# A threshold search between ScalarE and GpSimd: integer keys with a scale per round, one operation between two rounds

## The chip, the cores and the metric

The kernel runs on all 8 cores of one Trainium2 chip, one batch element per core, with no exchange between them. The time is the device time of the slowest core in microseconds. A core has five engines that run their own instruction streams and meet by semaphores: TensorE (PE in the profile; PEld is its weight load), VectorE (DVE), ScalarE (ACT), GpSimd (POOL) and SyncE (SP), which issues the transfers. POOLq, ACTq and DVEq are the engines' sequencers, where waits and drains stand.

## What is computed

Two layers of cross attention and feed-forward on x of 8 x 256 x 256 with a context of 8 x 1601 x 256. The change concerns the last of the four parts, a feed-forward with ternary weights that keeps, in each token's row of 1024 hidden values, only those at least as large as the 102nd largest:

```python
z = x_flat @ ternary_quant(W_syn).T + b_syn
k = max(1, int(N * (1.0 - TARGET_SPARSITY)))
topv, _ = jax.lax.top_k(z, k)
thresh = topv[:, -1:]
hidden = jnp.where(z >= thresh, jax.nn.relu(z), 0.0)
out = hidden @ ternary_quant(W_out).T + b_out
out = out.reshape(B, S, D)
return layernorm(x + out, gamma, beta)
```

N is 1024 and k is 102. Everything ahead of it (the self and cross attention of 8 groups with their projection, a mixing by eight summed factors, a linear attention) is left as it is.

## The kernel before

A core holds its 256 tokens as two tiles of 128, one token per partition. The order of the instructions on every engine is written out by hand, and each wait is a semaphore with a constant. After the attention the tail of the program has one chain from step to step: a layer norm, a small product, a residual, the next layer norm. TensorE makes z of tile 0 and then of tile 1 from the third layer norm's output, in the buffer pS; VectorE adds b_syn (`biased`) and leaves z in the space of pT_cross.

The two tiles then find their 102nd largest value in different ways, side by side.

- **Tile 1, on VectorE alone.** 13 times the eight largest of a row are found (L1595, MAX8) and struck out (L1598, MATCH_REPLACE8). Then `hidden(1, ...)` (L1582) makes the hidden values in two halves.
- **Tile 0, bit by bit.** A positive float's bit pattern grows with its value, so the threshold is built as a 31-bit pattern from the highest bit down. For the first SCALAR_BITS = 23 bits ScalarE counts: it applies Sign to (bound - z) over the 1024 values and accumulates the signs in `count` (L797), and GpSimd decides from the count whether the bit is set and writes the next `bound`. The 8 low bits are then VectorE's: it compares z with `bound`, accumulating the count (L1604), makes a step (L1173) and adds it to the low half of `bound` (L1608). `hidden(0, bound)` follows.

VectorE prepares ScalarE's operand in `zw`, which is the space of xp: z with its 8 low bits set to one (L1172 as a line, an OR on uint32), and signals `keys_ready`.

GpSimd's part is `bound_by_bits`. `bound` is an f32 column whose two uint16 halves are written apart. In each round four operations run: L478 makes the step from the count, L480 adds it to `found_next` into a half of `bound`, L489 adds the step to `found`, and L491 makes `found_next` for the next bit. The semaphore `bound_ready`, which frees ScalarE for the next round and in the end VectorE, is set by the drain behind L480 (L483 in the profile's sequencer rows); `counted` is set by ScalarE's drain (L798). Ahead of the search GpSimd makes the differences for the ternary weights of W_out (L457, `ternary_less`), and behind it two additions of 128x1024 (L464, `straight_through`), which read and write SBUF and set `wout_ready`, for which TensorE waits with the product of tile 1 (L1163). Both tiles end with that product, a layer norm with GpSimd's square roots (L419, L421), and the store.

While the search runs, TensorE has no work but some filling products (L972), written to keep it active: two behind each of VectorE's rounds on tile 1, and one behind each of the rounds 5, 6 and 7 of the 8 low bits.

Of the kernel before, what the change touches and what calls it, by code (L numbers as in the profile page):

```python
# [20 lines left out]
F16 = mybir.dt.float16  # L21
U16 = mybir.dt.uint16
U32 = mybir.dt.uint32
ALU = mybir.AluOpType
ACT = mybir.ActivationFunctionType
AX = mybir.AxisListType

CORES, P = 8, 128
# [21 lines left out]
N = 1024  # L50
TOPK = int(N * (1.0 - 0.9))
TOPK_ROUNDS = -(-TOPK // 8)
VALUE_BITS = 31
SCALAR_BITS = 23
# [52 lines left out]
def build(nc, x, ctx_t, mask, wg, wp, cols, rows, ident_in, gamma, beta, factors, w_small, wf, wsyn, wout, bv_rows, out):  # L107
    es = ExitStack()
    with es:
        def sb(name, shape, dt=F32):  # L110
            return es.enter_context(nc.sbuf_tensor(name, shape, dt))
# [4 lines left out]
        def sem(name):  # L116
            return es.enter_context(nc.semaphore(name))
# [117 lines left out]
        z = big[:, 16 * S:16 * S + ST * N].rearrange("p (s n) -> p s n", s=ST)  # L235
        zw = xp[:, :, 0:N]
# [2 lines left out]

        bound = sb("bound", [P, 1])  # L240
        bound_bits = bound[:].bitcast(U16)
        found, found_next = sb("found", [P, 1]), sb("found_next", [P, 1])
        count, step = sb("count", [P, 2]), sb("step", [P, 2])
        compared = [early[:, 24 * S:24 * S + N // 2].bitcast(BF16), pT_self[:].rearrange("p h t s -> p (h t s)")[:, 0:N // 2].bitcast(BF16)]
        yout = xn
# [43 lines left out]
        keys_ready, counted, bound_ready, round_done = sem("keys_ready"), sem("counted"), sem("bound_ready"), sem("round_done")  # L289
# [124 lines left out]
        def _(pool):  # L414
# [51 lines left out]

            def bound_by_bits():

                pool.memset(bound_bits[:, 0:1], 0)
                pool.memset(bound_bits[:, 1:2], 1 << 14)  # L470
                pool.memset(found[:], 0.0)
                pool.memset(found_next[:], 1 << 13)
                pool.drain().then_inc(bound_ready, 1)
                for n in range(SCALAR_BITS):
                    half, bit = divmod(VALUE_BITS - 1 - n, 16)

                    pool.wait_ge(counted, n + 1)
                    pool.tensor_scalar(step[:, 0:1], count[:, 0:1], N - 2 * TOPK + 1.0, 1 << bit, ALU.is_le, ALU.mult)  # L478
                    pool.drain()
                    pool.tensor_scalar(bound_bits[:, half:half + 1], step[:, 0:1], found_next[:], None, ALU.add)  # L480
                    if bit == 0:
                        pool.memset(bound_bits[:, 0:1], 1 << 15)
                    pool.drain().then_inc(bound_ready, 1)  # L483

                    if bit == 0:
                        pool.memset(found[:], 0.0)
                        pool.memset(found_next[:], 1 << 14)
                    else:
                        pool.tensor_tensor(found[:], found[:], step[:, 0:1], ALU.add)  # L489
                        pool.drain()  # L490
                        pool.tensor_scalar(found_next[:], found[:], (1 << bit) >> 2, None, ALU.add)  # L491
                    pool.drain()

            pool.memset(bd_sb[:], 0.0)
# [72 lines left out]
        def _(act):  # L567
# [135 lines left out]
            for c in range(4):  # L703
                act.wait_ge(s_full, seen.next(s_full))
                w = min(512, T - 512 * c)
                for o in range(KC):
                    i = act.activation(lkT[:, o, 512 * c:512 * c + w], pS[:, 2 * (c % 2) + o, 0:w], ACT.Identity,
                                       bias=col["bk"][:, o:o + 1], scale=lscale[:, 0:1])
# [85 lines left out]
            act.wait_ge(keys_ready, 1)  # L794
            for n in range(SCALAR_BITS):
                act.wait_ge(bound_ready, n + 1)
                act.activation(compared[0], zw[:, 0, :], ACT.Sign, bias=bound[:], scale=-1.0, accum_out=count[:, 0:1])  # L797
                act.drain().then_inc(counted, 1)  # L798
            for f in range(4):
                act.wait_ge(t_full[f % 2], seen.next(t_full[f % 2]))  # L800
# [366 lines left out]
        def _(dve):  # L1167
            seen = Seen()

            def ts(o, i, s1, op0, s2=None, op1=None):  # L1170
                if op1 is None:
                    return dve.tensor_scalar(o, i, s1, None, op0)  # L1172
                return dve.tensor_scalar(o, i, s1, s2, op0, op1)  # L1173
# [19 lines left out]
            def weight_root(p, sums):  # L1193
# [3 lines left out]
                dve.drain()  # L1197
                ts(wroot[:].bitcast(U32), wtop[:].bitcast(U32), 1, ALU.logical_shift_right)
                dve.drain()
                ts(wroot[:].bitcast(U32), wroot[:].bitcast(U32), HALF_BIAS, ALU.add)  # L1200
                dve.drain()
# [384 lines left out]


            biased(0)
            ts(zw[:, 0, :].bitcast(U32), z[:, 0, :].bitcast(U32), (1 << (VALUE_BITS - SCALAR_BITS)) - 1, ALU.bitwise_or)
            dve.drain().then_inc(keys_ready, 1)  # L1590

            biased(1)
# [7 lines left out]
            hidden(1, m8[:, (TOPK - 1) % 8:(TOPK - 1) % 8 + 1])  # L1600

            dve.wait_ge(bound_ready, SCALAR_BITS + 1)
            for bit in reversed(range(VALUE_BITS - SCALAR_BITS)):
                dve.tensor_scalar(compared[1], z[:, 0, :], bound[:], None, ALU.is_ge, ALU.add, accum_out=count[:, 1:2])  # L1604
                dve.drain()
                ts(step[:, 1:2], count[:, 1:2], TOPK - 0.5, ALU.is_lt, -float(1 << bit), ALU.mult)
                dve.drain().then_inc(round_done, 1)
                dve.scalar_tensor_tensor(out=bound_bits[:, 0:1], in0=bound_bits[:, 0:1], scalar=float((1 << bit) >> 1), in1=step[:, 1:2],  # L1608
                                         op0=ALU.add, op1=ALU.add)
                dve.drain()  # L1610
# [70 lines left out]
```

## Time and profile before

| | us |
|---|---|
| three runs shown | 639.41, 654.50, 655.84 (median 654.5) |
| profiled execution, its time | 639.03 |
| its slowest core, first to last instruction | 636.1 |
| busy in that span: TensorE | 538.0 (85%) |
| VectorE | 483.7 (76%) |
| ScalarE | 377.5 (59%) |
| GpSimd | 293.8 (46%) |

A line of the timeline gives the start in the span, the busy length, engine, line of the program, operation, output and inputs with their shapes, and in brackets how long the engine had been idle and what released it. Names of shared spaces stand for their users: pT_cross as an input of VectorE here is z, xp is `zw`. A comparison with an accumulated result shows as two operations, the second reads the accumulator.

### The profile page before, as it was taken

Reading aid. Unit: us, or ns where it says so; the run is one execution under the profiler, and the core shown is the slowest. Engines: PE = TensorE matmul, PEld = TensorE weight load, DVE = VectorE, ACT = ScalarE, POOL = GpSimd, SP = SyncE. Lnnn points to the kernel's source line nnn. Section 1 sums busy time; section 2 is a strip of 40 time slices with the busy share of each in tenths; the row PEclk is TensorE's granted clock in tenths of the full one; section 3 lists DMA queues with packets and bytes.
Section 4 is the critical chain, followed back from the end, with each engine's and each line's share of the span. In section 5 each row is a group of like instructions: output and inputs, shape, how many; then the busy total and the mean of one; then the engine's idle time right before and its main releaser. Section 6 shows DMA issues by size and latency. Waiting matters only on the chain.

```text
span 636.1 us, 10820 instructions; the slowest of 8 cores (627.6 to 636.1 us)
## 1 busy us (share of the span) xinstructions
PE 538.0 (85%) x3564; PEld 405.1 (64%) x3564; DVE 483.7 (76%) x1211; ACT 377.5 (59%) x714; POOL 293.8 (46%) x366
## 2 busy tenths in 40 slices
PE   0897989897999999899899999899899788877435
PEld 0365878565886787787777778678767757422122
DVE  2947583779889998998998999975867555589466
ACT  1392454667757767867767756756775565055510
POOL 2000145238547546645736827736646325334440
PEclk9995999999899999999999999999999898789869
DMA  8202020000300200200200000000730000000000
GB/s 219 85 2 100 2 98 3 2 1 1 101 1 2 100 1 2 100 1 2 94 8 1 35 2 1 30 6 0 241 133 1 0 2 0 0 1 1 1 1 16
DMA packets 5751, 22.15 MB, mean 35 GB/s; under 512 B 1216, under 2 KB 2368, under 8 KB 4288
## 3 DMA queue, kind: packets, MB, share of 16 engines
q1 hardware_dynamic: 5168, 20.88, 9.7%
q10 hardware_dynamic: 528, 0.59, 0.5%
q8 instruction: 28, 0.46, 0.3%
q14 instruction: 27, 0.22, 0.1%
HBM read 21.21 MB, written 0.26 MB: 34 GB/s over the span
## 4 chain that ended last, share of the span: by engine, by line
PE 36%; issue 27%; DVE 11%; POOLq 10%; DVEq 6%; ACT 5%; POOL 4%; DMA 1%; ACTq 1%; SPq 0%
PE pS L819 11%; PE pM L819 9%; PE pO L819 9%; PE pT L922 3%; DVEq L1275 2%; DVEq L1323 2%; DVE w16p L1250 2%; DMA ident<-ident_in 1%; DVE w16m L1250 1%; ACT nat L571 1%; POOLq L543 1%; POOLq L483 1%; DVE diag L1172 1%; DVE fm L1172 1%; DVE w16m L1172 1%
## 5 line engine op out<-in xcount | busy, mean ns | idle before, releaser
L819 PE MATMUL pO<-pT_cross,v 128*128 128x256 f32 (+3 forms) x442 | 96.1, 370 | 0.0
L819 PEld LDWEIGHTS pO<-pT_cross,v 128*128 128x128 f32 (+1 forms) x442 | 78.9, 194 | 8.6
L571 ACT ACTIVATE nat<-pM,gsp 128x256 f32<-128x256 f32 x82 | 36.2, 462 | 68.6 <-PE pM L819 66.6
L819 PE MATMUL pS<-kx,qk 128*128 128x512 f16 (+1 forms) x384 | 70.4, 333 | 2.2 <-ACT xp L633 1.2
L922 PE MATMUL pT<-ident,xp 128*128 128x128 f32 (+1 forms) x480 | 65.9, 277 | 5.3 <-ACT pT_cross L571 4.1
L633 ACT ACTIVATE xp<-pS,nmx,expscale 128x1601 f32<-128x1601 f32 x32 | 53.9, 1686 | 22.9 <-DVE nmx L1172 22.9
L1274 DVE TENSOR_REDUCE mx<-pS 128x1 f32<-128x1601 f32 x32 | 58.2, 1820 | 9.0 <-PE pS L819 8.4
L922 PEld LDWEIGHTS pT<-ident,xp 128*128 128x128 f32 (+1 forms) x480 | 55.1, 142 | 8.0 <-issue 4.9
L819 PEld LDWEIGHTS pS<-kx,qk 128*128 128x128 f16 x384 | 35.1, 98 | 38.4 <-ACT xp L633 1.7
L972 PE MATMUL pS<-bd_sb,ident 128*128 128x512 f32 x88 | 47.0, 664 | 13.6 <-DVEq L1596 10.2
L819 PE MATMUL pM<-w16m,ctx_space 128*128 128x256 f16 (+1 forms) x456 | 56.7, 273 | 1.5 <-ACT stage L599 1.2
L429 POOL TENSOR_TENSOR vare_n<-mv_q,eps_col 128x10 f32<-128x10 f32 x8 | 1.7, 209 | 119.9 <-DVE mv_q L1264 119.9
L571 ACT ACTIVATE pT_cross<-pT 128x512 f32<-128x512 f32 (+1 forms) x96 | 43.3, 486 | 8.9 <-PE pT L922 3.1
L819 PEld LDWEIGHTS pM<-w16m,ctx_space 128*128 128x128 f16 (+1 forms) x456 | 43.2, 99 | 7.4 <-ACT v L571 1.6
L434 POOL TENSOR_TENSOR nat<-nat,rstd_n 128x1280 f32<-128x1280 f32 (+2 forms) x24 | 45.3, 1886 | 3.4
L1172 DVE TENSOR_SCALAR w16m<-wraw,comb 128x256 f16<-128x256 f32 (+1 forms) x56 | 44.6, 847 | 0.0
L448 POOL TENSOR_TENSOR xT_space<-fbf,fm 128x256 f32<-128x256 bf16 x32 | 21.4, 668 | 49.6 <-DVE fm L1173 48.4
L972 PEld LDWEIGHTS pS<-bd_sb,ident 128*128 128x128 f32 x88 | 17.0, 210 | 39.8 <-DVEq L1596 20.6
L797 ACT ACTIVATE pT_cross<-xp,bound 128x1024 bf16<-128x1024 f32 x23 | 26.4, 1148 | 26.5 <-POOLq L483 19.7
L431 POOL TENSOR_TENSOR rstd_n<-vare_n,half_col 128x10 f32<-128x10 f32 (+2 forms) x24 | 38.5, 1604 | 3.4
L441 POOL TENSOR_TENSOR kx<-stage,kx 128x512 f16<-128x512 f32 (+1 forms) x32 | 33.5, 1057 | 11.7 <-ACTq L603 10.6
L441 POOL TENSOR_TENSOR qk<-stage,qk 128x512 f16<-128x512 f32 (+1 forms) x24 | 23.9, 997 | 31.6 <-ACTq L603 31.6
(275 smaller groups left out, 1214.9 us busy)
## 6 DMA issues: line engine op xcount, KB each, us to landing
wraw<-wg SPq DMA_DIRECT2D x8, 1024.0 KB, 6.2
wraw<-wp SPq DMA_DIRECT2D x8, 512.0 KB, 6.8
nat<-factors SPq DMA_DIRECT2D x1, 2048.0 KB, 10.7
nat<-ctx_t SPq DMA_DIRECT2D x2, 800.5 KB, 11.4
w16m<-wsyn SPq DMA_DIRECT2D x1, 1024.0 KB, 6.8
w16m<-wout SPq DMA_DIRECT2D x1, 1024.0 KB, 10.3
stage<-w_small ACTq DMA_DIRECT2D x1, 512.0 KB, 7.3
wraw<-w_small SPq DMA_DIRECT2D x2, 256.0 KB, 11.2
```

Of the source, the lines that this page charges most:

```text
L431: pool.tensor_tensor(rstd_n[:, 0:n], vare_n[:, 0:n], half_col[:, 0:n], ALU.pow)
L434: pool.tensor_tensor(rows_, rows_, rstd_n[:, 0:n].unsqueeze(2).to_broadcast([P, n, D]), ALU.mult).then_inc(norm_ready, 1)
L441: pool.tensor_tensor(o[1], stage[:, k % 2, 0:w], o[0], ALU.subtract).then_inc(lo_made, 1)
L448: pool.tensor_tensor(fsum, fbf[:, k % 2, :], fm[:, k % 2, :], ALU.add)
L571: return act.activation(o, i, ACT.Copy, scale=scale)
L633: i = act.activation(xp[:, b, 0:T], pS_all[:, 0:T], ACT.Exp, bias=nmx[:, b, 0:1], scale=expscale[:, 1:2], accum_out=rsum[:, b, 0:1])
L797: act.activation(compared[0], zw[:, 0, :], ACT.Sign, bias=bound[:], scale=-1.0, accum_out=count[:, 0:1])
L819: i = pe.matmul(o, a, b, start=first and n == 0, stop=last and n == len(pairs) - 1, skip_group_check=lax)
L922: i = pe.transpose(pT[c % 2][0:m, (t - lo) * P:(t - lo) * P + P], xp[:, b, at:at + m], ident[:])
L972: pe.matmul(pS[:, 3, :] if bank is None else bank, ident[:], bd_sb[:, 1, :], start=True, stop=True)
L1172: return dve.tensor_scalar(o, i, s1, None, op0)
L1274: dve.tensor_reduce(mx[:, b, 0:1], pS_all[:, 0:T], AX.X, ALU.max)
```

## The change

It concerns four places. The keys are no longer floats: VectorE shifts z's bit pattern right by 8 as int32, which gives 23-bit integers. ScalarE reads these integers and multiplies them by a constant of the instruction, -2^-(23 - n) in round n, so that the bits found so far are the whole part and the candidate bit is worth a half; its bias is the new column `lead`. With `lead` the number found so far plus a half (less an offset smaller than the keys' spacing, so that no key meets it exactly), the next one is 2 `lead` - 0.5, plus one if the count says so. So GpSimd needs one operation once the count is there, `lead` = (count <= C) + `lead_next`, and its own semaphore sets `bound_ready`, with no drain ahead of it. `lead_next` = 2 `lead` - 0.5 is computed behind it, ahead of the wait for the next count. After the last round `lead` is the 23-bit number itself, and VectorE turns it into the bit pattern `bound` by a multiplication by 2^8 and an addition of 2^7, written as uint32, before its 8 low bits. The number of rounds (23 and 8) stays.

```diff
--- before.py
+++ after.py
@@ -21,6 +21,7 @@
 F16 = mybir.dt.float16
 U16 = mybir.dt.uint16
 U32 = mybir.dt.uint32
+I32 = mybir.dt.int32
 ALU = mybir.AluOpType
 ACT = mybir.ActivationFunctionType
 AX = mybir.AxisListType
@@ -239,7 +240,8 @@
 
         bound = sb("bound", [P, 1])
         bound_bits = bound[:].bitcast(U16)
-        found, found_next = sb("found", [P, 1]), sb("found_next", [P, 1])
+        lead, lead_next = sb("lead", [P, 1]), sb("lead_next", [P, 1])
+        keys = zw[:, 0, :].bitcast(I32)
         count, step = sb("count", [P, 2]), sb("step", [P, 2])
         compared = [early[:, 24 * S:24 * S + N // 2].bitcast(BF16), pT_self[:].rearrange("p h t s -> p (h t s)")[:, 0:N // 2].bitcast(BF16)]
         yout = xn
@@ -466,29 +468,13 @@
 
             def bound_by_bits():
 
-                pool.memset(bound_bits[:, 0:1], 0)
-                pool.memset(bound_bits[:, 1:2], 1 << 14)
-                pool.memset(found[:], 0.0)
-                pool.memset(found_next[:], 1 << 13)
+                pool.memset(lead[:], 0.5 - 2.0 ** -(SCALAR_BITS + 1))
                 pool.drain().then_inc(bound_ready, 1)
                 for n in range(SCALAR_BITS):
-                    half, bit = divmod(VALUE_BITS - 1 - n, 16)
-
+                    pool.tensor_scalar(lead_next[:], lead[:], 2.0, -0.5, ALU.mult, ALU.add)
+                    pool.drain()
                     pool.wait_ge(counted, n + 1)
-                    pool.tensor_scalar(step[:, 0:1], count[:, 0:1], N - 2 * TOPK + 1.0, 1 << bit, ALU.is_le, ALU.mult)
-                    pool.drain()
-                    pool.tensor_scalar(bound_bits[:, half:half + 1], step[:, 0:1], found_next[:], None, ALU.add)
-                    if bit == 0:
-                        pool.memset(bound_bits[:, 0:1], 1 << 15)
-                    pool.drain().then_inc(bound_ready, 1)
-
-                    if bit == 0:
-                        pool.memset(found[:], 0.0)
-                        pool.memset(found_next[:], 1 << 14)
-                    else:
-                        pool.tensor_tensor(found[:], found[:], step[:, 0:1], ALU.add)
-                        pool.drain()
-                        pool.tensor_scalar(found_next[:], found[:], (1 << bit) >> 2, None, ALU.add)
+                    pool.tensor_scalar(lead[:], count[:, 0:1], N - 2 * TOPK + 1.0, lead_next[:], ALU.is_le, ALU.add).then_inc(bound_ready, 1)
                     pool.drain()
 
             pool.memset(bd_sb[:], 0.0)
@@ -794,7 +780,7 @@
             act.wait_ge(keys_ready, 1)
             for n in range(SCALAR_BITS):
                 act.wait_ge(bound_ready, n + 1)
-                act.activation(compared[0], zw[:, 0, :], ACT.Sign, bias=bound[:], scale=-1.0, accum_out=count[:, 0:1])
+                act.activation(compared[0], keys, ACT.Sign, bias=lead[:], scale=-(2.0 ** -(SCALAR_BITS - n)), accum_out=count[:, 0:1])
                 act.drain().then_inc(counted, 1)
             for f in range(4):
                 act.wait_ge(t_full[f % 2], seen.next(t_full[f % 2]))
@@ -1586,7 +1572,7 @@
 
 
             biased(0)
-            ts(zw[:, 0, :].bitcast(U32), z[:, 0, :].bitcast(U32), (1 << (VALUE_BITS - SCALAR_BITS)) - 1, ALU.bitwise_or)
+            ts(keys, z[:, 0, :].bitcast(I32), VALUE_BITS - SCALAR_BITS, ALU.arith_shift_right)
             dve.drain().then_inc(keys_ready, 1)
 
             biased(1)
@@ -1600,6 +1586,9 @@
             hidden(1, m8[:, (TOPK - 1) % 8:(TOPK - 1) % 8 + 1])
 
             dve.wait_ge(bound_ready, SCALAR_BITS + 1)
+            LOW = VALUE_BITS - SCALAR_BITS
+            ts(bound[:].bitcast(U32), lead[:], 2.0 ** LOW, ALU.mult, 2.0 ** (LOW - 1), ALU.add)
+            dve.drain()
             for bit in reversed(range(VALUE_BITS - SCALAR_BITS)):
                 dve.tensor_scalar(compared[1], z[:, 0, :], bound[:], None, ALU.is_ge, ALU.add, accum_out=count[:, 1:2])
                 dve.drain()
```

GpSimd at the start of the search. The row of 128x1024 is the end of the ternary work ahead of it, the MEMSETs set the first bound, `step` to `found_next` are one round. Before:

```order
L457 TENSOR_TENSOR nat<-nat,w16m 128x1024
L469 MEMSET bound 128x1
L470 MEMSET bound 128x1
L471 MEMSET found 128x1
L472 MEMSET found_next 128x1
L478 TENSOR_SCALAR step<-count 128x1 [waits counted]
L480 TENSOR_SCALAR bound<-step,found_next 128x1
L489 TENSOR_TENSOR found<-found,step 128x1
L491 TENSOR_SCALAR found_next<-found 128x1
```

The same place now:

```order
L459 TENSOR_TENSOR nat<-nat,w16m 128x1024
L471 MEMSET lead 128x1
L474 TENSOR_SCALAR lead_next<-lead 128x1
L477 TENSOR_SCALAR lead<-count,lead_next 128x1 [waits counted]
L474 TENSOR_SCALAR lead_next<-lead 128x1
L477 TENSOR_SCALAR lead<-count,lead_next 128x1 [waits counted]
```

Of the four small operations of a round two are left; the wait for the count stood in front of L478 with L480 still to come, and now stands in front of the only operation that ScalarE waits for (L477), the other (L474) having moved ahead of the wait.

GpSimd at the end of the search, where the last decision is followed by the additions for the output weights (`w16m` with `nat`). Before:

```order
L478 TENSOR_SCALAR step<-count 128x1 [waits counted]
L480 TENSOR_SCALAR bound<-step,found_next 128x1
L489 TENSOR_TENSOR found<-found,step 128x1
L491 TENSOR_SCALAR found_next<-found 128x1
L464 TENSOR_TENSOR w16m<-w16m,nat 128x1024 x2
L561 TENSOR_TENSOR xres<-xres,wraw 128x256 [waits late_in,xn_ready]
L561 TENSOR_TENSOR xres<-xres,wraw 128x256
```

Now:

```order
L474 TENSOR_SCALAR lead_next<-lead 128x1
L477 TENSOR_SCALAR lead<-count,lead_next 128x1 [waits counted]
L466 TENSOR_TENSOR w16m<-w16m,nat 128x1024 x2
L547 TENSOR_TENSOR xres<-xres,wraw 128x256 [waits late_in,xn_ready]
L547 TENSOR_TENSOR xres<-xres,wraw 128x256
```

Between the last decision and the additions two small operations are gone.

VectorE between the two tiles: the last MAX and the two halves of the hidden values of tile 1, then the first of the low bits of tile 0. Before:

```order
L1595 MAX m<-xp 128x8
L1582 SCALAR_TENSOR_TENSOR xp<-pT_cross,m 128x512 x2
L1604 TENSOR_SCALAR pT_self,count<-pT_cross,bound 128x1024 [waits bound_ready]
L1173 TENSOR_SCALAR step<-count 128x1
L1608 SCALAR_TENSOR_TENSOR bound<-bound,step 128x1
```

Now:

```order
L1581 MAX m<-xp 128x8
L1568 SCALAR_TENSOR_TENSOR xp<-pT_cross,m 128x512 x2
L1159 TENSOR_SCALAR bound<-lead 128x1 [waits bound_ready]
L1593 TENSOR_SCALAR pT_self,count<-pT_cross,bound 128x1024
L1159 TENSOR_SCALAR step<-count 128x1
L1597 SCALAR_TENSOR_TENSOR bound<-bound,step 128x1
```

The wait for `bound_ready` has moved to a new small operation, which makes `bound` from `lead`; the comparison stands behind it.

## Rows read from the trace of the kernel before

**Rows 1.** The cores: microseconds from first to last instruction, granted TensorE clock.
```profile
core 4: 636.1 us, clock 0.950
```

**Rows 2.** The page's chain that ended last, by engine.
```profile
PE 36%; issue 27%; DVE 11%; POOLq 10%; DVEq 6%; ACT 5%; POOL 4%; DMA 1%; ACTq 1%; SPq 0%
```

**Rows 3.** Timeline, one round: start, length, engine, line, operation, idle time before.
```profile
560.90 1.15 ACT L797 ACTIVATE pT_cross<-xp,bound 128x1024 bf16<-128x1024 f32 x1 [0.93 <-POOLq L483]
...
561.35 0.21 POOL L491 TENSOR_SCALAR found_next<-found 128x1 f32<-128x1 f32 x1 [0.16 <-issue]
...
562.25 0.22 POOL L478 TENSOR_SCALAR step<-count 128x1 f32<-128x1 f32 x1 [0.69 <-ACTq L798]
...
562.64 0.30 POOL L480 TENSOR_SCALAR bound<-step,found_next 128x1 uint16<-128x1 f32 x1 [0.17 <-issue]
...
563.02 1.15 ACT L797 ACTIVATE pT_cross<-xp,bound 128x1024 bf16<-128x1024 f32 x1 [0.88 <-POOLq L483]
```

**Rows 4.** Timeline: first comparison, VectorE's last operations on tile 1, its release.
```profile
558.74 1.15 ACT L797 ACTIVATE pT_cross<-xp,bound 128x1024 bf16<-128x1024 f32 x1 [6.81 <-DVEq L1590]
...
595.25 1.42 DVE L1582 SCALAR_TENSOR_TENSOR xp<-pT_cross,m 128x512 f32<-128x512 f32 x2
...
607.88 1.28 DVE L1604 TENSOR_SCALAR_CACHE_REDUCE pT_self<-pT_cross,bound 128x1024 bf16<-128x1024 f32 x1 [11.21 <-POOLq L483]
```

**Rows 5.** GpSimd's groups by line and shape: count, busy time, mean ns.
```profile
L480 POOL TENSOR_SCALAR bound<-step,found_next 128x1 uint16<-128x1 f32 x23 | 6.8, 298 | 3.9 <-issue 3.9
...
L478 POOL TENSOR_SCALAR step<-count 128x1 f32<-128x1 f32 x23 | 5.5, 241 | 21.6 <-ACTq L798 21.6
...
L491 POOL TENSOR_SCALAR found_next<-found 128x1 f32<-128x1 f32 x22 | 4.6, 208 | 3.5 <-issue 3.5
```

**Rows 6.** Timeline: an operation that signals by itself, and its waiter.
```profile
523.94 0.55 POOL L421 TENSOR_TENSOR rstd<-vare,half_col 128x1 f32<-128x1 f32 x1
...
524.52 2.42 DVE L1173 TENSOR_SCALAR xn<-xres,mv,rstd 128x256 f32<-128x256 f32 x1 [0.49 <-POOL rstd L421]
```

**Rows 7.** Timeline: the one long L478.
```profile
596.15 0.59 POOL L478 TENSOR_SCALAR step<-count 128x1 f32<-128x1 f32 x1 [0.69 <-ACTq L798]
```

**Rows 8.** Timeline: VectorE around the making of the keys.
```profile
556.68 1.22 DVE L1573 TENSOR_TENSOR pT_cross<-pS,b_syn_rows 128x1024 f32<-128x1024 f32 x1 [2.86 <-PE pS L819]
...
557.98 0.69 DVE L1172 TENSOR_SCALAR xp<-pT_cross 128x1024 uint32<-128x1024 uint32 x1
```

**Rows 9.** ScalarE's groups by line and shape, 500 to 637 us.
```profile
L797 ACT ACTIVATE pT_cross<-xp,bound 128x1024 bf16<-128x1024 f32 x23 | 26.4, 1148 | 26.5 <-POOLq L483 19.7 <-DVEq L1590 6.8
...
L670 ACT ACTIVATE kx<-kx,round_cols 128x1024 f32<-128x1024 f32 x1 | 1.1, 1149 | 0.1
...
L802 ACT ACTIVATE pT_cross<-pT 128x512 f32<-128x512 f32 x4 | 2.4, 598 | 18.2 <-PE pT L1154 17.9
```

**Rows 10.** Timeline behind the search, 608 to 614 us.
```profile
608.68 4.64 POOL L464 TENSOR_TENSOR w16m<-w16m,nat 128x1024 f32<-128x1024 f32 x2
...
609.25 0.15 DVE L1173 TENSOR_SCALAR step<-count 128x1 f32<-128x1 f32 x1
...
609.52 1.52 DVE L1608 SCALAR_TENSOR_TENSOR bound<-bound,step 128x1 uint16<-128x1 uint16 x1
...
612.77 0.57 DVE L1608 SCALAR_TENSOR_TENSOR bound<-bound,step 128x1 uint16<-128x1 uint16 x1
...
613.43 5.02 PEld L1163 LDWEIGHTS pO<-w16m,pT_cross 128*128 128x128 f32 x16 [16.29 <-POOLq L465]
...
613.44 1.28 DVE L1604 TENSOR_SCALAR_CACHE_REDUCE pT_self<-pT_cross,bound 128x1024 bf16<-128x1024 f32 x1
```

**Rows 11.** All L1608: duration in ns (least/median/most), first and last start.
```profile
L1608 DVE SCALAR_TENSOR_TENSOR bound<-bound,step x8: 162/163/1520, 609.5 to 624.6; 128x1 uint16<-128x1 uint16 x8
```

**Rows 12.** Windows: busy time by engine, then TensorE's granted clock, DMA share, GB/s.
```profile
595.00:608.00 13.00, 2.16 (x10) 1.20 (x10) 1.67 (x4) 8.04 (x14) 5.81 (x25) 0.69 0.00 1
...
614.00:625.00 11.00, 7.58 (x21) 4.58 (x20) 9.26 (x25) 0.00 (x0) 0.97 (x2) 0.87 0.00 0
```

## Prediction

> **What bounds the kernel now.** I read the spans of the cores first. The profiled core, the slowest, ran 636.1 us at a granted clock of 0.950 [rows 1]; every core does the same work, so a time saved in one stage is saved on all of them. The profiled execution took 639.03 us, 2.93 us more than that span. Next the chain that ended last: TensorE holds 36% of the span, but the sequencer of GpSimd (POOLq) holds 10% and GpSimd's own work 4% [rows 2]. The place to look for those 10% is the threshold search near the end.
>
> The timeline of that stage shows one round as a loop of two engines [rows 3]. ScalarE starts its comparison (L797) at 560.90; GpSimd starts L478 at 562.25, L480 at 562.64, and ScalarE's next comparison starts at 563.02. So a round is 2.12 us: 1.35 us from ScalarE's start to GpSimd's first operation, 0.39 us to its second, 0.38 us back to ScalarE. GpSimd's other two small operations (L489, then L491 at 561.35 for 0.21 us) lie under ScalarE's 1.15 us and cost nothing. TensorE and VectorE are in neither part of the loop.
>
> Is the loop the bound of its stage? The first comparison starts at 558.74, VectorE starts the last two operations on the other tile (L1582) at 595.25 and is through at 596.67, and then it waits until 607.88, 11.2 us, for the last decision [rows 4]. The 23 rounds thus take 607.88 - 558.74 = 49.14 us (23 x 2.12 = 48.8, the rest is one collision, below), and 11.2 us of them are exposed. That is also the cap: a search that ends before 596.7 leaves VectorE as the bound.
>
> **The decision between two rounds.** On the path the change replaces L478, a drain, L480 and a drain by one operation, whose own semaphore frees ScalarE. The 1.35 us ahead of it stay, if ScalarE's part stays. The new operation is not in the trace: two arithmetic steps, one of them with a [128,1] operand. Its neighbours are L478 (two steps, constants) at 0.22 us and L480 (one step with such an operand, uint16 out) at 0.30 us; their group means are 241 and 298 ns [rows 5]. L491, one step with constants, has 208 ns [rows 5], so a second step costs next to nothing and the operand, or the uint16 output, some 0.09 us. I take 0.30 us, L480's, because both have that operand; the bounds are 0.22 and 0.30, and the far row for a dearer operation is L421, 0.55 us [rows 6]. The way back is 0.08 us in a round (562.94 to 563.02), with a drain in it. Where an operation itself signals, as L421 ending at 524.49 does, VectorE follows at 524.52, 0.03 us later [rows 6]. I take 0.04, bounds 0.03 and 0.08. The new round is 1.35 + 0.30 + 0.04 = 1.69 us, between 1.60 and 1.73.
>
> The operation that prepares lead_next runs behind the decision: about 0.15 us of drain, 0.21 us (L491's), 0.15 us of drain, so 0.5 us under the 1.35 us that pass until the count comes. Its cost is nothing; if that cover were gone it would be 0.5 us a round. Four memsets become one ahead of the first round, and GpSimd waits for ScalarE there in any case: nothing.
>
> **A collision.** One L478 took 0.59 us instead of 0.22, at 596.15, while VectorE ran L1582 (595.25 to 596.67) [rows 4, 7]: 0.37 us on the path, and it ended 0.07 us after VectorE did. With rounds of 1.69 us the decisions start at 558.74 + 1.35 + 1.69 k; the one with k = 21 comes at 595.58, inside L1582 again. It would end at about 596.07 if let in between the two halves, and at 596.74 if not, instead of 595.88: 0.2 to 0.9 us, and nothing if the rounds are a little off. I keep 0.37 us. The Trainium skill (SBUF — State Buffer, "Who interferes with whom") states that a VectorE instruction with two SBUF inputs contends with a GpSimd instruction that reads SBUF, and that who issues first keeps the shared ports for its whole instruction; by that rule the term would be one of the two ends, not the value between them, and the rows above fit it.
>
> So VectorE is released at 558.74 + 23 x 1.69 + 0.37 = 597.98 instead of 607.88: 9.90 us earlier. VectorE comes free 1.3 us before, so the rounds still set the end, barely.
>
> **The keys.** VectorE makes them by a shift (int32) instead of an OR (uint32): 0.69 us now [rows 8]. ScalarE's start waits for that. I take the same 0.69; the bound is a shift at the pace of the 1024-element addition beside it, 1.22 us [rows 8], so 0 to 0.5 us, once. ScalarE reads int32 in place of f32 in all 23 comparisons. Its rows show no dependence on the output format: 1148 ns for 1024 elements to bf16, 1149 ns to f32 [rows 9]. No row has an integer input. I take 1.15 us unchanged; the price if that is wrong is a rival below.
>
> **After the search.** VectorE gets one new small operation, lead to bound. L1173 on 128x1 takes 0.15 us and the next operation starts 0.27 us after it did [rows 10]: +0.27 us on the path. Then the lock. Before, GpSimd begins L464 (two additions of 2.3 us) at 608.68, 0.80 us after VectorE's release, and VectorE's first two L1608 are held until an addition ends: 1.52 and 0.57 us, where the median is 0.16 [rows 11], so the third comparison starts 613.44 - 607.88 = 5.56 us after the release [rows 4, 10]. In the new program nothing stands between the last decision and those additions but a drain and no further operation, so they begin some 0.12 us after the release instead of 0.80 and end at +4.76. Counted from the release: conversion to +0.27, comparison and step to +1.91, L1608 held to +2.48, the second held to +4.78, the third comparison at +4.88. That is 5.56 - 4.88 = 0.68 us earlier, conversion included. TensorE's multiplication for the other tile also waits for those additions (16.29 us idle until 613.43 [rows 10]); it comes with them, some 10.6 us earlier, and stays in front of the last rounds. Behind the eighth comparison nothing is changed.
>
> **Sum.** 9.90 + 0.68 = 10.58 us; 639.03 - 10.58 = 628.4 us, 1.7% less. The least saving of the case: round 1.73 (-0.9), collision 0.9 (-0.5), slow shift (-0.5), 8.7 us, 630.4. The most: the search reaches the cap, 11.2 + 0.68 = 11.9 us, 627.2. With half a microsecond for TensorE's clock in the tail, which is granted at 0.69 of full speed while TensorE idles for the search and at 0.87 afterwards [rows 12], the own range of the forecast is 626.5 to 631.
>
> **Rivals.** VectorE becomes the bound by the shared ports. At 1.60 us a round the last decision falls at 595.5, and GpSimd starts its additions at about 595.7, while VectorE is still in L1582. The half that starts at 595.97 would be held until the first addition ends, 598.0, and VectorE be free at 598.7 instead of 596.7. Saved: 607.88 - 598.7 = 9.2 us, plus up to 1.5 us for two L1608 that are not held any more (1.36 + 0.41, less 0.27 for the conversion): 10.7 us, 628.3 us. For it speaks that the margin is 1.3 us only; against it that two rows (L480, the drain) must both be beaten. The time hardly tells it from the forecast, the trace does. By the Trainium skill (SBUF — State Buffer, "Who interferes with whom") the one that issues first blocks the other fully, which is this case; the held L1608 of 1.52 us agrees.
>
> The decision is dear. If the new operation costs what L421 does, 0.55 us, and returns in 0.08, the round is 1.98 us; saved are 23 x 0.14 + 0.68 = 3.9 us, 635.1 us. Against it: L421 is a power, L478 and L480 are the same kind of instruction as the new one.
>
> ScalarE reads integers slowly (the other side). 512 elements take 598 ns and 1024 take 1148 [rows 9], so 1024 elements at half the pace would add 1.1 us a round, 25.3 us: 639.03 - 10.58 + 25.3 = 653.8 us. It decides from 10.58 / 23 = 0.46 us more per comparison on; below that the kernel is still faster. Only the lack of an integer row speaks for it.
>
> The change doesn't do what it says. If preparing lead_next ended up on the path (0.5 us a round, more than the 0.43 gained), the time would be about 640 us. The order of the program puts it ahead of the wait for the count, so it has its 1.35 us.
>
> **Chances.** The forecast 0.74, VectorE as the bound 0.12 (same time), a dear decision 0.05, slow integers 0.04, nothing gained 0.05. About 2% (12.8 us) is what a measurement of this kernel can tell from no change. The sum stops at 11.9 us, so faster by more needs help from outside it, 0.10; slower by over 2% is the integer case, 0.04; within 2% the rest, 0.86. As to the level: the three runs shown are 639.41, 654.50 and 655.84 us; the profiled execution belongs with the lowest, 15.5 us under the median, and nothing in its rows says what parts them. The saving doesn't depend on it, but a figure for the changed kernel taken at the upper level would be 654.5 - 10.6 = 643.9 to 655.8 - 10.6 = 645.3. I give that a quarter. The range therefore reaches from 626 to 645.5 us.
>
> **What would show it.** ScalarE's comparisons 1.69 us apart and still 1.15 us long; GpSimd's decision at 0.30 us with ScalarE following within 0.05; VectorE's idle time ahead of the conversion about 1.3 us instead of 11.2; two held L1608, at about 0.57 us each, in place of 1.52 and 0.57. I am wrong if a comparison grows by more than a tenth of a microsecond, if a decision waits for its own preparation, or if VectorE is held in its last operations on the other tile.

## The result, and the profile after

The first comparison gives a ratio of 0.9853 to the kernel before, with a 95% interval of 0.9823 to 0.9883; the profiled execution took 628.46 us against 639.03 (forecast: 628.4). The comparison, and every time of a whole execution given below, leaves out executions in which the cores of one die or of both ran at a lower clock and some 14 us or more longer; the plain median of all six, 636.27 us against 654.82, has them in it. So the kernel is faster by 1.5%, and the interval is far from 1.

The cores of the profiled execution, with the slowest and the two that matter below (as [rows 1]):

```profile
core 3: 626.7 us, clock 0.932
...
core 6: 620.7 us, clock 0.958
```

The page's chain that ended last (as [rows 2]): GpSimd's sequencer has 8% where it had 10%.

```profile
PE 37%; issue 27%; DVE 11%; POOLq 8%; DVEq 6%; ACT 4%; POOL 4%; DMA 1%; ACTq 1%; SPq 0%
```

One round on the timeline of core 3, answering to [rows 3]. The lines of the program have moved: L783 is the comparison, L477 the decision, L474 makes lead_next.

```profile
593.80 1.15 ACT L783 ACTIVATE pT_cross<-xp,lead 128x1024 bf16<-128x1024 int32 x1 [0.44 <-POOL lead L477]
593.94 0.19 POOL L474 TENSOR_SCALAR lead_next<-lead 128x1 f32<-128x1 f32 x1 [0.17 <-issue]
...
595.16 0.29 POOL L477 TENSOR_SCALAR lead<-count,lead_next 128x1 f32<-128x1 f32 x1 [1.04 <-ACTq L784]
595.49 1.15 ACT L783 ACTIVATE pT_cross<-xp,lead 128x1024 bf16<-128x1024 int32 x1 [0.44 <-POOL lead L477]
```

The reader is to see four things. The round is 595.49 - 593.80 = 1.69 us. The decision takes 0.29 us and ScalarE follows 0.04 us after its end. The comparison of int32 takes the 1.15 us that f32 took. And L474 is over at 594.13, so that GpSimd waits 1.04 us for the count: the cover is there.

The end of the search on the same core, answering to [rows 4, 7, 10, 11]:

```profile
595.63 1.41 DVE L1568 SCALAR_TENSOR_TENSOR xp<-pT_cross,m 128x512 f32<-128x512 f32 x2
...
596.85 0.35 POOL L477 TENSOR_SCALAR lead<-count,lead_next 128x1 f32<-128x1 f32 x1 [1.04 <-ACTq L784]
597.23 0.15 DVE L1159 TENSOR_SCALAR bound<-lead 128x1 uint32<-128x1 f32 x1 [0.19 <-POOL lead L477]
597.36 4.65 POOL L466 TENSOR_TENSOR w16m<-w16m,nat 128x1024 f32<-128x1024 f32 x2 [0.17 <-issue]
...
599.14 0.58 DVE L1597 SCALAR_TENSOR_TENSOR bound<-bound,step 128x1 uint16<-128x1 uint16 x1
...
601.46 0.57 DVE L1597 SCALAR_TENSOR_TENSOR bound<-bound,step 128x1 uint16<-128x1 uint16 x1
...
602.12 1.28 DVE L1593 TENSOR_SCALAR_CACHE_REDUCE pT_self<-pT_cross,bound 128x1024 bf16<-128x1024 f32 x1
```

VectorE waited 11.21 us here before [rows 4]; now 0.19 on this core and 1.21 on core 6. The two held additions to bound are 0.58 and 0.57 us in place of 1.52 and 0.57, and the third comparison starts 602.12 - 597.23 = 4.89 us after the release, 4.88 having been forecast.

**The last piece differs by core.** From `hidden(0, ...)` to the end core 3 takes 13.2 us, core 6 takes 11.3, as all cores did before. The rows of TensorE's last product (L1149; least, median and most in ns), core 3 first:

```profile
L1149 PE MATMUL pM<-w16m,pT_cross x16: 435/437/522, 616.7 to 620.7; 128*128 128x256 f32 x16
```

```profile
L1149 PE MATMUL pM<-w16m,pT_cross x16: 379/379/454, 611.7 to 615.0; 128*128 128x256 f32 x16
```

Six of the eight cores of this one execution, core 3 among them, had a mean granted clock of 0.932 to 0.937. It is low ahead of the search already, where TensorE's instructions are the same in both programs. The first three lines (as [rows 12]) are core 3: ahead of the search, during it and at the end. The last two are core 4 of the kernel before, whose search starts within 0.4 us of the same point:

```profile
541.00:558.00 17.00, 15.31 (x35) 7.84 (x34) 9.22 (x12) 1.53 (x4) 6.49 (x8) 0.70 0.00 0
...
558.00:596.00 38.00, 32.27 (x54) 10.96 (x53) 33.30 (x40) 27.84 (x45) 10.55 (x44) 0.78 0.00 1
...
613.00:627.00 14.00, 7.68 (x26) 5.21 (x26) 6.18 (x16) 1.19 (x2) 1.49 (x4) 0.73 0.06 20
```

```profile
541.00:558.00 17.00, 14.67 (x36) 7.62 (x35) 9.01 (x13) 1.53 (x4) 6.33 (x10) 0.78 0.00 0
558.00:596.00 38.00, 27.85 (x55) 9.69 (x53) 34.07 (x41) 22.30 (x36) 15.42 (x69) 0.96 0.00 1
```

In stretches of 10 us the clock of core 3 is nowhere above 0.81 from 510 us on; core 4 before is granted 1.00 (2.4 GHz) from 570 to 590 us, where core 3 has 0.81. Below, "held at 0.81" stands for such a core.

The start of the search lies at 550.2 to 558.7 us on the cores before and at 554.0 to 558.4 after; in a second run of the changed kernel it lies at 547.1 to 558.1 on six cores, so it scatters without the change. So the sharpest measure of it is the time **from the first comparison to the end of the core**: 77.4 us on all eight cores before, 66.7 on cores 6 and 7 after, 67.3 to 68.3 on the others. The sum of the prediction says 77.4 - 10.6 = 66.8.

### The profile page after: what moved, and what is told of

It reads as the page before. It is cut to its first block, busy times and chain, and to the rows that moved or that the text cites. A ratio compares the mean times of both kernels' runs of the same rounds, so it can differ in the third digit from the quotient of the medians.

```text
span 626.7 us, 10727 instructions; the slowest of 8 cores (620.7 to 626.7 us)
## 1 busy us (share of the span) xinstructions
PE 548.5 (88%) x3564; PEld 409.8 (65%) x3564; DVE 482.3 (77%) x1212; ACT 377.6 (60%) x714; POOL 283.6 (45%) x316
## 4 chain that ended last, share of the span: by engine, by line
PE 37%; issue 27%; DVE 11%; POOLq 8%; DVEq 6%; ACT 4%; POOL 4%; DMA 1%; ACTq 1%; SPq 0%
PE pS L805 11%; PE pM L805 10%; PE pO L805 10%; PE pT L908 3%; DVEq L1261 2%; DVEq L1309 2%; DVE w16p L1236 2%; DMA ident<-ident_in 1%; DVE w16m L1236 1%; POOLq L478 1%; ACT nat L557 1%; POOLq L529 1%; PE pT L1029 1%; DVE diag L1158 1%; DVE fm L1158 1%
## 5 line engine op out<-in xcount | busy, mean ns | idle before, releaser
L908 PE MATMUL pT<-ident,xp 128*128 128x128 f32 (+1 forms) x480 | 65.9, 277 | 5.5 <-ACT pT_cross L557 4.3
L958 PE MATMUL pS<-bd_sb,ident 128*128 128x512 f32 x88 | 54.5, 758 | 8.1 <-DVEq L1582 5.7
L958 PEld LDWEIGHTS pS<-bd_sb,ident 128*128 128x128 f32 x88 | 18.8, 232 | 38.9 <-DVEq L1582 18.5
L443 POOL TENSOR_TENSOR kx<-stage,kx 128x512 f16<-128x512 f32 (+1 forms) x32 | 33.5, 1057 | 13.2 <-ACTq L589 12.1
L783 ACT ACTIVATE pT_cross<-xp,lead 128x1024 bf16<-128x1024 int32 x23 | 26.4, 1149 | 16.9 <-POOL lead L477 9.8
```

Of the source, the lines that this page charges most:

```text
L443: pool.tensor_tensor(o[1], stage[:, k % 2, 0:w], o[0], ALU.subtract).then_inc(lo_made, 1)
L783: act.activation(compared[0], keys, ACT.Sign, bias=lead[:], scale=-(2.0 ** -(SCALAR_BITS - n)), accum_out=count[:, 0:1])
L908: i = pe.transpose(pT[c % 2][0:m, (t - lo) * P:(t - lo) * P + P], xp[:, b, at:at + m], ident[:])
L958: pe.matmul(pS[:, 3, :] if bank is None else bank, ident[:], bd_sb[:, 1, :], start=True, stop=True)
```

## The experiments

All times in this table are from the profiled executions; "to the end" is from the first comparison to the core's last instruction. Cores held at 0.81 there are left out: six in the first run of the changed kernel (67.3 to 68.3 us), two in its third (67.3 and 67.4).

| kernel | round, us | to the end, us |
|---|---|---|
| before (also twice more) | 2.12 | 77.3 to 77.5 |
| changed (also twice more) | 1.69 | 66.6 to 66.8 |
| drain kept | 1.73 | 67.4 to 67.5 |
| preparation behind the wait | 2.03 | 74.2 to 74.3, core 0 75.2 |
| additions ahead of the search | 1.69 | 65.7 to 65.9, core 7 66.5 |
| 21 + 10 bits | 1.69 | 71.6 to 71.8 |
| 21 + 10 bits, additions ahead | 1.69 | 67.5 and 68.7 |
| additions in pieces | 1.69 | 65.9 to 66.1 |

**The kernel before against itself, and the changed kernel again.** No edit.

> The kernel before, timed against itself. It shows how far apart two series of the same program come out. If a comparison of this kernel tells nothing under 2%, the ratio's interval should be about 0.98 to 1.02; if the resolution is that of the comparison made (0.3% either way), the interval is 0.997 to 1.003 and a change of 1.5% stands clear of it. Also: if the granted clock near 0.93 that several cores showed in the runs of the changed kernel is a matter of the chip and not of the change, cores at 0.93 should turn up here as well; if the change brings it, none will.

> The changed kernel once more, beside it. Ratio to before 0.984 by the sum of the prediction (10.6 us of 639), 0.985 by the first comparison; ScalarE's comparisons 1.69 us apart again. On a core whose clock is undisturbed the time from the first comparison to the end should be 66.7 us (core 6 of the first trace), against 77.4 before; on one at the lower clock 68.3, all of the difference behind the search, in TensorE's last product.

This leaves 637.11 us for the first beside 639.22 of its reference, and 627.73 and 628.29 us for the second. To the end: 77.4 us on all cores, and 66.6 to 66.8 on all eight cores of the changed kernel. One execution of the kernel before beside one of its reference gives no interval, so both went again to another chip:

> The changed kernel beside it, on a chip that may be quieter than the one of its second run. 66.7 us from first comparison to end on cores at the upper clock; ratio to before 0.983 to 0.985. If the comparison resolves 0.3 to 0.4% as the first did, the change stands clear of no change by far.

> The kernel before against itself, on the same chip: a ratio of 1.000, with an interval of 0.4% either way if that is the resolution, of 2% either way if the bound named in the prediction was right.

They gave 628.13, 628.30 and 628.61 us for the changed kernel; 636.82, 637.24, 639.18 and 639.71 for the one before (mean 638.24, a ratio of 1.000 to the 638.42 of its reference, as expected). The means of all are 628.35 and 638.27, a ratio of 0.984. The reference left one execution here too, so there is no interval; the spread has to do. The five executions of the unchanged kernel lie within 2.9 us, 0.45% of the time. On a third chip, that of the additions ahead of the search below, eleven of them lie within 5.0 us (634.56 to 639.58), 0.8%. The lowest of these is still 5.1 us above the highest of the changed kernel's eight executions on all chips (627.73 to 629.45).

What holds a core at 0.81 stays open. The change alone does not: none of the changed kernel's five executions named here has a core under 0.958, while two of the three in the first comparison have six such cores each (0.932 to 0.937). Nor is a clock of 0.81 peculiar to the changed kernel. Core 2 of the kernel before, in the trace of its own repetition:

```profile
220.00:360.00 140.00, 138.52 (x851) 109.24 (x850) 105.41 (x312) 87.72 (x178) 69.92 (x63) 0.81 0.08 24
```

One more execution of it had two cores at a mean of 0.935 with spans of 632.5 and 633.2 us. But no trace of it shows 0.81 behind 500 us. The changed kernel shows it there twice, in its first trace and, on another chip, on cores 4 and 5 of its third, so that it is more prone to it there is not excluded.

**The drain kept.** The changed kernel, but:

```diff
-                    pool.tensor_scalar(lead[:], ..., ALU.is_le, ALU.add).then_inc(bound_ready, 1)
-                    pool.drain()
+                    pool.tensor_scalar(lead[:], ..., ALU.is_le, ALU.add)
+                    pool.drain().then_inc(bound_ready, 1)
```

> The changed kernel, with bound_ready set again by a drain behind the decision instead of by the decision itself. If the signal's way is worth what the rows give (0.08 us with a drain, 0.04 without), the round is 1.73 us in place of 1.69 and the time 0.9 us longer than the changed kernel's. Rival: the drain is the larger part of the gain, so that the round goes to 1.85 or more (+4 us). The rest of the 0.43 us per round then belongs to the operation and the drain that were merged away.

```profile
571.10 1.15 ACT L783 ACTIVATE pT_cross<-xp,lead 128x1024 bf16<-128x1024 int32 x1 [0.49 <-POOLq L478]
...
572.47 0.29 POOL L477 TENSOR_SCALAR lead<-count,lead_next 128x1 f32<-128x1 f32 x1 [1.07 <-ACTq L784]
572.84 1.15 ACT L783 ACTIVATE pT_cross<-xp,lead 128x1024 bf16<-128x1024 int32 x1 [0.49 <-POOLq L478]
```

The decision ends at 572.76 and ScalarE follows 0.08 us later; the round is 1.74 us. The rival is out. The three kernels divide the 10.7 us. From the first comparison to VectorE's release it is 49.1 us before, 39.9 here and 39.1 in the changed kernel (core 6): the merged operation and its drain are worth 9.2 us, the way of the signal 0.8, and the last 0.7 lie behind the release. The first two include collisions with L1582 or L1568: the kernel before pays one (0.37 us) and the changed kernel another (0.29), this one none, so the signal alone gives some 1.1 us. As a whole (628.18 and 629.24 us) this kernel can't be told from the changed one.

**The preparation behind the wait.**

```diff
-                    pool.tensor_scalar(lead_next[:], lead[:], 2.0, -0.5, ALU.mult, ALU.add)
-                    pool.drain()
                     pool.wait_ge(counted, n + 1)
+                    pool.tensor_scalar(lead_next[:], lead[:], 2.0, -0.5, ALU.mult, ALU.add)
+                    pool.drain()
```

> The changed kernel, with lead_next made after the wait for the count instead of ahead of it: the same work, its cover gone. If it was hidden, the round grows by its 0.19 us and the 0.15 us of the drain, to 2.03 us, and the time by 23 x 0.34 = 7.8 us, which leaves 2 to 3 us of the gain. If it stood on the path already, nothing changes.

```profile
571.26 1.15 ACT L783 ACTIVATE pT_cross<-xp,lead 128x1024 bf16<-128x1024 int32 x1 [0.79 <-POOL lead L477]
...
572.61 0.19 POOL L475 TENSOR_SCALAR lead_next<-lead 128x1 f32<-128x1 f32 x1 [1.38 <-ACTq L784]
572.97 0.29 POOL L477 TENSOR_SCALAR lead<-count,lead_next 128x1 f32<-128x1 f32 x1 [0.17 <-issue]
573.30 1.15 ACT L783 ACTIVATE pT_cross<-xp,lead 128x1024 bf16<-128x1024 int32 x1 [0.79 <-POOL lead L477]
```

The round is 2.04 us here, and it is 7.6 us more to the end, with no collision in it, where 7.8 were expected (635.03 to 635.80 us as a whole). Core 0 needs 0.9 us more than the others: its clock is 0.79 in the 8 us around the end of its last bits (609.5 to 617.5), where core 7 has 1.00 in the same place, and its filling products end later. A second small operation on the path costs 0.19 us and 0.17 until the next starts. The cover was real.

**VectorE and GpSimd at the shared ports.** Two kernels, one execution of each, with 21 bits for ScalarE and 10 for VectorE, the second with the additions ahead of the search:

```diff
-SCALAR_BITS = 23
+SCALAR_BITS = 21
...
                 pool.drain().then_inc(bound_ready, 1)
+                straight_through(flat(wout_sb), 1, wout_ready)
                 for n in range(SCALAR_BITS):
...
             bound_by_bits()
-            straight_through(flat(wout_sb), 1, wout_ready)
```

> The changed kernel with 21 bits by ScalarE and 10 by VectorE instead of 23 and 8. The last decision falls 37.4 - 1.7 = 35.7 us after the first comparison, and VectorE begins its last operations on the other tile at 36.5 and would end them at 37.9. Plain sum: VectorE is the bound, does two more bits of 1.90 us and loses the 1.2 us that it idles in the changed kernel: 66.7 + 3.8 - 1.2 = 69.3 us from first comparison to end, less 0.8 as no bit is held any more: 68.5. By the rival of the prediction (VectorE held by the shared ports): GpSimd's additions begin at 35.9 and hold VectorE's last operations until one or both have ended (38.2 or 40.5): 70.2 to 72 us, with operations of far over 0.75 us at that line.

> The same with the additions ahead of the search: nothing of GpSimd's is left that could hold VectorE. 68.5 us from first comparison to end by both theories; the difference to the run with the additions behind the search is what the ports cost there: nothing by the plain sum, 2 to 3 us by the rival.

The last decision now falls before VectorE has done its last operations on tile 1. With the additions behind the search, on core 0:

```profile
593.48 0.29 POOL L477 TENSOR_SCALAR lead<-count,lead_next 128x1 f32<-128x1 f32 x1 [1.04 <-ACTq L784]
...
593.93 5.09 POOL L466 TENSOR_TENSOR w16m<-w16m,nat 128x1024 f32<-128x1024 f32 x2 [0.16 <-issue]
...
594.88 4.69 DVE L1568 SCALAR_TENSOR_TENSOR xp<-pT_cross,m 128x512 f32<-128x512 f32 x2
```

L1568 takes 4.69 us for its two halves instead of 1.41, and the additions 5.09 instead of 4.65. One by one (least, median and most in ns):

```profile
L1568 DVE SCALAR_TENSOR_TENSOR xp<-pT_cross,m x2: 1943/2385/2827, 594.9 to 596.7; 128x512 f32<-128x512 f32 x2
L466 POOL TENSOR_TENSOR w16m<-w16m,nat x2: 2341/2566/2792, 593.9 to 596.2; 128x1024 f32<-128x1024 f32 x2
```

The two engines take turns. The first addition ends at 596.27 and VectorE's first half at 596.82, 0.55 us later; the second addition, held meanwhile, ends at 599.02, and the second half at 599.57, again 0.55 later. With the additions ahead L1568 takes 1.93 (the additions of `betav`, L547, meet it), and the time to the end is 71.6 against 68.7 on this core: the ports cost 2.9 us, nearly all of it the 4.69 against 1.93 of this line. (On four cores it is 67.5; there the additions hold the shift of the keys, which starts the count later. More on that below.) The rival of the prediction is a real mechanism of this kernel, and dearer than reckoned there: the prediction had one half held, for 2.0 us, and here both are, 3.3 us together. It stayed away from the changed kernel because the search ends some 1.2 us after VectorE's own work, and 0.2 us after it on core 3.

**The additions ahead of the search,** with 23 bits, the second and third hunk of that diff.

> The changed kernel, with GpSimd's two additions of 128x1024 for the output weights moved from behind the search to ahead of it, where GpSimd waits some 6 us for the first count. If they hold VectorE's first two additions to bound (0.58 and 0.57 us where 0.16 is normal), these go to 0.16 us each and the time from the first comparison to the end falls from 66.7 to 65.9 us; the whole is 0.8 us under the changed kernel, a ratio to before near 0.983. Rival: the additions now meet VectorE's two-input work or its shift ahead of the search and delay the first comparison by up to 2.3 us, so that the time is the same or longer though the stretch behind is shorter.

Behind the first comparison all is as expected, 65.7 to 65.9 us. But on core 7, the slowest, the rival holds too; the rows are the two additions as a group, the shift of the keys, and the first comparison:

```profile
557.22 4.73 POOL L466 TENSOR_TENSOR w16m<-w16m,nat 128x1024 f32<-128x1024 f32 x2 [0.18 <-issue]
...
559.92 2.59 DVE L1158 TENSOR_SCALAR xp<-pT_cross 128x1024 int32<-128x1024 int32 x1
...
562.57 1.15 ACT L783 ACTIVATE pT_cross<-xp,lead 128x1024 bf16<-128x1024 int32 x1 [7.01 <-DVEq L1576]
```

The shift takes 2.59 us, where it took 0.69 [rows 8], and ends at 562.51, 0.56 us after the additions do (561.95). How long it is held depends on how much of the additions is left when it comes: 2.03 us on core 7, 0.33 on core 3, where it takes 0.88. The ratio is 0.9854, interval 0.9813 to 0.9895, so the comparison shows no gain over the changed kernel's 0.9853; the six executions lie between 625.78 and 633.69 us.

**The additions in pieces,** the version that follows from the last two: nothing behind the search, nothing ahead of it.

```diff
                     pool.drain()
+                    if 1 <= n <= 8:
+                        half, at = divmod(n - 1, 4)
+                        part = flat(wout_sb)[:, half * N + 256 * at:half * N + 256 * at + 256]
+                        pool.tensor_tensor(part, part, tern[1][half][:, 256 * at:256 * at + 256], ALU.add)
                     pool.wait_ge(counted, n + 1)
...
             bound_by_bits()
-            straight_through(flat(wout_sb), 1, wout_ready)
+            pool.drain().then_inc(wout_ready, 1)
```

> The changed kernel, with the two additions for the output weights cut into 8 of 256 columns, one in each of the rounds 1 to 8 of the search, between lead_next and the wait for the count. One takes 0.72 us (L547's size) and GpSimd idles 1.04 us there, so the rounds should stay at 1.69 us; VectorE runs only one-input work meanwhile, and nothing holds the two low bits afterwards. From first comparison to end 65.8 us (66.7 in the changed kernel), and the shift for the keys keeps its 0.69 us on every core, unlike in the run with the additions ahead of the search. Ratio to before 0.982. Rival: the pieces do not fit their gap and each of the eight rounds grows by 0.1 us or more, which eats the 0.85 us.

```profile
561.23 0.19 POOL L474 TENSOR_SCALAR lead_next<-lead 128x1 f32<-128x1 f32 x1 [0.17 <-issue]
561.56 0.73 POOL L479 TENSOR_TENSOR w16m<-w16m,nat 128x256 f32<-128x256 f32 x1
562.46 0.29 POOL L481 TENSOR_SCALAR lead<-count,lead_next 128x1 f32<-128x1 f32 x1 [0.17 <-ACTq L788]
```

A piece ends at 562.29 and the decision still waits for ScalarE's count: the rounds stay at 1.69 us. 65.9 to 66.1 us to the end on every core, 0.7 less than the changed kernel, a little short of the 0.9 expected. Its executions took 626.15, 627.01, 627.19 and 627.78 us, mean 627.0, beside the changed kernel's 628.35 on the same chip, where the lowest was 628.13. By these means it is the best of all versions, 0.982 of the kernel before, as expected; with four executions against three the gain over the changed kernel is small but without overlap.

## Why the prediction was right or wrong

**The step that failed is the bound between a change and none.** The prediction put its forecast of 1.7% into the class "within 2%" with 0.86 and called 2% "what a measurement of this kernel can tell from no change". The comparison told 1.47% with 0.30% either way, and the unchanged kernel, repeated, lies within 0.45% on one chip and 0.8% on another. No row was given for the 2%; the only spread at hand was the 16 us between the three runs shown, of which the prediction itself says that nothing in its rows parts them, and the comparison does not use the two upper ones. The forecast saving, 10.6 us or 1.7%, was thus a change that a comparison resolves, and the 0.86 for "within 2%" did not say so.

The terms of the sum, on core 6 where nothing else is said:

- The decision, taken as 0.30 us: 0.29. The way back, 0.04 us: 0.04. The round, 1.69 us: 1.69. That the operand and not the uint16 output makes L480 dearer than L491 is now shown, as the new operation writes f32 and costs the same.
- The preparation hidden: shown by taking its cover away, which makes 7.6 us more.
- The collision, 0.37 us: on core 6 the decision with k = 21 takes 0.58 us inside L1568 and costs 0.29, as the rows below show; on core 3 it came ahead of L1568, and the last one took 0.35 instead of 0.29.
- VectorE's slack ahead of the release, 1.3 us: 1.21 on core 6, but 0.19 on core 3. There TensorE, held at 0.81, had z of tile 1 ready later (VectorE's two additions of b_syn start 4.2 us apart, on core 6 3.4), and the 13 rounds on tile 1 moved with it. The prediction had taken that cap as fixed, and the rounds all but reached it.
- The keys: int32 costs ScalarE nothing, 1149 ns; the rival on the other side is out.
- After the search: +0.27 for the conversion and two holds of 0.57: all as forecast, 4.89 for 4.88 (core 3).
- TensorE's clock in the tail was mis-sized. Given 0.5 us either way, it lengthened the stretch behind the release by 0.9 to 1.9 us on the six cores of the first profile that were held at 0.81. That 628.46 us still met the forecast is partly chance: the slowest core's span fell by 9.4 us only (636.1 to 626.7), and what lies around the span by 1.2 (2.93 to 1.76), of which the sum had nothing. The better test of the sum is the stretch from the first comparison on: 10.7 us measured on cores 6 and 7, 10.58 forecast.

The shared-port rival did not occur in the changed kernel, but its mechanism is real: it costs 2.9 us where the search ends early. The Trainium skill (SBUF — State Buffer, "Who interferes with whom") says that an instruction of VectorE with two SBUF inputs, or one in a two-port mode, and one of GpSimd that reads SBUF exclude each other for their whole length. The trace agrees for L1568, which has two inputs: 4.69 us, each half ending 0.55 us after an addition of GpSimd's. The shift has one input and is held too, 2.59 us; that agrees only if it ran in a two-port mode, which no row shows. The two ends that the prediction gave for the collision can also be told apart, on core 6 of the changed kernel:

```profile
590.53 1.42 DVE L1568 SCALAR_TENSOR_TENSOR xp<-pT_cross,m 128x512 f32<-128x512 f32 x2
...
590.86 0.58 POOL L477 TENSOR_SCALAR lead<-count,lead_next 128x1 f32<-128x1 f32 x1 [1.03 <-ACTq L784]
```

The first half ends at 591.28, the decision at 591.44 and the second half, not lengthened, at 591.95: the decision waited for the first half and got in between. That is the lower end. The one of [rows 7] started behind its first half and ended behind the second: the upper end.

## What to carry to other kernels

In a loop between two engines only what stands between "the last input is there" and "the signal is out" counts: merge it into one operation, prepare the rest behind it in the partner's time, and check that this time is still there. When such a loop gets shorter, look at who comes next and at what the freed engine will start early, for it may collide with the work that has just become the bound; long work of GpSimd that no one waits for fits in pieces into the gaps of its own loop. And before a forecast is called "within noise", ask how well the executions that a comparison uses agree, not how far all of them lie apart.

## What the runs showed of the hardware

- ScalarE reads 128x1024 of int32 as fast as f32 (1149 against 1148 ns), scale and bias applied.
- GpSimd: a second arithmetic step in a small operation costs nothing visible (L474, two constants, 0.19 us; L491 before, one, 0.21), a [128,1] operand 0.10 us (L477, 0.29), a further dependent small operation 0.36 us with its drain.
- VectorE and GpSimd take turns: two operations of VectorE with two inputs against two additions of GpSimd took 4.69 us instead of 1.41, and the additions 5.09 instead of 4.65. A one-input shift on VectorE is held as well: 2.59 us instead of 0.69. A short decision got in between two halves of L1568 (0.58 us instead of 0.29) without lengthening the second.
- On six cores the granted clock was nowhere above 0.81 from 510 us on, ahead of any difference between the two programs in TensorE's work. With it the last 16 products of 128x256 take 437 ns each (median) on all six, instead of 379 on the other two: 0.87 of the speed.
